# Expert scatters whose empty slots write a spare row of their own tile, and a new instruction order

**Trace summary.** How to read it: one execution, slowest core, us unless ns; L and a number is a source line. 1 busy time by engine, 2 the same in 40 slices (tenths; PEclk the granted TensorE clock), 3 DMA queues, 4 the chain that set the end, 5 groups by cost and what they waited for, 6 DMA issues and landing times.

```text
span 543.5 us, 7472 instructions
## 1 busy us (share of the span) xinstructions
PE 505.8 (93%) x2480; PEld 383.8 (71%) x2480; DVE 358.6 (66%) x734; ACT 293.7 (54%) x575; POOL 275.8 (51%) x207
## 2 busy tenths in 40 slices
PE   8987999859999999999987999899999999999993
PEld 5544577646777865768966888777777777777882
DVE  4999987867998679967799979323233242323356
ACT  4868788557877578977573542333334333333220
POOL 0545546636726714473254492646667665563200
PEclk9999999989999999999999999999999999999996
DMA  8800040020302000031700759422232223222148
GB/s 288 343 2 1 1 154 2 39 77 2 138 18 87 30 9 32 0 156 62 261 1 0 239 199 297 113 60 85 81 114 82 68 78 137 87 74 64 39 180 295
DMA packets 19765, 54.27 MB, mean 100 GB/s; under 512 B 3312, under 2 KB 5744, under 8 KB 19728
## 3 DMA queue, kind: packets, MB, share of 16 engines
q1 hardware_dynamic: 15216, 41.47, 21.9%
q0 software_dynamic: 4512, 12.33, 7.7%
HBM read 36.09 MB, written 17.70 MB: 99 GB/s over the span
## 4 chain that ended last, share of the span: by engine, by line
PE 67%; DVE 15%; ACT 7%; DMA 4%; issue 3%; POOL 2%; SPq 1%; DVEq 0%; POOLq 0%; ACTq 0%
PE bank L275 46%; PE bank L437 9%; PE bank L350 2%; PE bank L496 2%; PE bank L469 2%; DMA y_rows<-m_y,dest 1%; DMA ga<-y_rows 1%; DVE fe L1025 1%; PE bank L357 1%; DVE tk L968 1%; DVE bn L872 1%; PE bank L339 1%; DMA xg<-xn_rows,tab 1%; DMA w_vec<-in_vec 1%; DVE m L966 1%
## 5 line engine op out<-in xcount | busy, mean ns | idle before, releaser
L1208 DVE TENSOR_TENSOR m_h<-m_h,bank 128x176 f32<-128x176 f32 x47 | 15.9, 338 | 93.9 <-ACT m_h L784 93.9
L1359 POOL DMA_INDIRECT y_rows<-m_y,dest x47 | 46.6, 992 | 52.8 <-DMA y_rows<-m_y,dest 29.0
L275 PE MATMUL bank<-mw,m_xt 128*128 x188 | 65.4, 470 | 0.9 <-issue 0.9
L275 PE MATMUL bank<-yhr,wsg_h 128*128 128x512 f32 x128 | 56.1, 438 | 3.3 <-DVE hs L1084 1.7
L1350 POOL DMA_INDIRECT xg<-xn_rows,tab x47 | 46.1, 981 | 20.1 <-issue 9.2
L275 PE MATMUL bank<-hyr,wsg_h 128*128 128x512 f32 x128 | 50.2, 392 | 0.0
L275 PE MATMUL bank<-yhr,wsg_l 128*128 128x512 f32 x128 | 50.1, 392 | 0.0
L275 PE MATMUL bank<-mw,m_ht 88*128 x188 | 48.4, 379 | 0.0
L275 PE MATMUL bank<-fe,w_qkv 128*128 128x512 f32 x96 | 44.5, 595 | 1.9 <-ACT fc L646 1.9
L275 PEld LDWEIGHTS bank<-mw,m_ht 88*128 88x128 f32 x188 | 35.3, 190 | 11.2 <-issue 0.3
L275 PEld LDWEIGHTS bank<-mw,m_xt 128*128 128x128 f32 x188 | 32.3, 190 | 14.2 <-issue 2.5
(11 more groups left out here) (240 smaller groups left out, 1427.1 us busy)
## 6 DMA issues: line engine op xcount, KB each, us to landing
mw<-in_gu SPq DMA_DIRECT2D x16, 352.0 KB
ga<-y_rows SPq DMA_DIRECT2D x8, 512.0 KB, 7.3
mw<-in_dn SPq DMA_DIRECT2D x16, 176.0 KB
wsg_w<-in_wsg SPq DMA_DIRECT2D x4, 512.0 KB, 14.3
spilled_r<-fb SPq DMA_DIRECT2D x4, 512.0 KB, 3.2
spilled_x<-fa SPq DMA_DIRECT2D x4, 512.0 KB, 2.7
xn_rows<-fg SPq DMA_DIRECT2D x4, 512.0 KB, 3.3
hx<-spilled_x SPq DMA_DIRECT2D x4, 512.0 KB, 4.7
```

The costliest lines, as they stand in the source:

```text
L275: mm = e.matmul(o, a, b, start=n == 0, stop=n == len(terms) - 1)
L1208: e.tensor_tensor(m_h[j % 3][:, :], m_h[j % 3][:, :], ps("ju", j)[:, 176:352], ALU.mult).then_inc(s["jh"], 1)
L1359: e.indirect_dma_start(out=y_d, out_offset=bass.IndirectOffsetOnAxis(ap=dest[:, j:j + 1], axis=0), in_=m_y[j % 3][:, :], in_offset=None).t ...
```

**Old kernel.**

| | us |
|---|---|
| median of the runs | 546.76 |
| profiled execution | 545.26 |
| its span | 543.5 |
| TensorE matmul busy | 505.8 (93%) |
| VectorE busy | 358.6 (66%) |
| ScalarE busy | 293.7 (54%) |
| GpSimd busy | 275.8 (51%) |

**Computes.**

```python
x = x + L0_attention(layernorm(x)) + L0_top32_gene_ffn(layernorm(x))
xn = layernorm(x)
# dense: attention with cumulative sums, then SwiGLU 256 -> 1024 -> 256
# routed: 16 experts of inner width 176, the best 2 for each token
scores = softmax(xn @ gate_w.T)
topk_w, topk_idx = top_k(scores, 2)
y = sum over the 2 of  topk_w * (silu(g) * u) @ w_down[e],   g, u = xn @ w_gate_up[e]
# shared expert: SwiGLU 256 -> 352 -> 256
x = x + L1_attention(xn) + y + shared(xn)
```

**Modification.** Slots without a token in tile j now write row j of `y_rows`, which has 48 spare rows ahead (`TW`) where it had one; the table of rows is made by one VectorE instruction more. The scatters count on three semaphores in turn, no scatter waits for the one before, and a result buffer is written again once its own scatter, three tiles earlier, has landed. The last batch's rows are stored in two transfers, each after its half of the last add. Some semaphores are shared. The lists of all five engines are in another order; the idle fillers that TensorE runs (`awake`) are 35 matmul calls where they were 31.

```diff
-        xn_d = nc.dram_tensor("xn_rows", (1 + NB * T, D), F32).ap()
-        y_d = nc.dram_tensor("y_rows", (1 + 2 * NB * T, D), F32).ap()
+        xn_d = nc.dram_tensor("xn_rows", (TW + NB * T, D), F32).ap()
+        y_d = nc.dram_tensor("y_rows", (TW + 2 * NB * T, D), F32).ap()
+        def scattered(j):
+            return d_my[j % 3], 16 * (j // 3 + 1)
...
-                e.tensor_tensor(dest[:, :], tab[:, :], rowv[:, TW:2 * TW], ALU.add).then_inc(s["rt"], 1)
+                e.tensor_tensor(rowv[:, TW:2 * TW], tab[:, :], rowv[:, TW:2 * TW], ALU.add).then_inc(s["rt"], 1)
+                q.wait_ge(s["rt"], 24)
+                e.tensor_tensor(dest[:, :], rowv[:, TW:2 * TW], iota[:, 0:TW], ALU.max).then_inc(s["rt"], 1)
...
             def jout(j):
                 if j > 2:
-                    q.wait_ge(d_my, 16 * (j - 2))
+                    q.wait_ge(*scattered(j - 3))
...
             def yput(j):
-                q.wait_ge(s["rt"], 24)
-                if j:
-                    q.wait_ge(d_my, 16 * j)
+                q.wait_ge(s["rt"], 25)
                 q.wait_ge(s["jy"], j + 1)
                 e.indirect_dma_start(out=y_d, out_offset=bass.IndirectOffsetOnAxis(ap=dest[:, j:j + 1], axis=0),
-                                     in_=m_y[j % 3][:, :], in_offset=None).then_inc(d_my, 16)
+                                     in_=m_y[j % 3][:, :], in_offset=None).then_inc(d_my[j % 3], 16)
...
             def yload(b, k):
-                q.wait_ge(d_my, 16 * TILES)
-                r = 1 + (k * NB + b) * T
+                for j in range(TILES - 3, TILES):
+                    q.wait_ge(*scattered(j))
+                r = TW + (k * NB + b) * T
...
+            def lasth(h):
+                q.wait_ge(s["od"], 2 * NB - 1 + h)
+                o = out[NB - 1].rearrange("(i p) d -> p i d", p=P)
+                e.dma_start(o[:, 2 * h:2 * h + 2, :], rows_[1][:, 2 * h:2 * h + 2, :]).then_inc(d_out, 16)
```

The end of TensorE's list, from the last tile on:

```diff
-            xdown(45, 0); dgate(3, 7, 3); xdown(46, 4); dup(3, 7, 1); dgate(3, 8, 2); dup(3, 8, 5); ddown(3, 6, 6, 7); dgate(3, 9, 0); ddown(3, 7, 6, 7)
-            dup(3, 9, 3); dgate(3, 10, 1); ddown(3, 8, 6, 7); ddown(3, 9, 6, 7); dup(3, 10, 4); ddown(3, 10, 6, 7)
+            xdown(45, 4); xdown(46, 2); ddown(3, 5, 6, 7); dgate(3, 7, 0); dup(3, 7, 1); dgate(3, 8, 3); dup(3, 8, 5); ddown(3, 6, 6, 7); dgate(3, 9, 4)
+            dup(3, 9, 2); ddown(3, 7, 6, 7); dgate(3, 10, 0); ddown(3, 8, 6, 7); dup(3, 10, 1); ddown(3, 9, 6, 7); ddown(3, 10, 6, 7)
```

More of the change, by code:

```diff
@@ L202, in build @@
         d_mw = d_stage[0:2]
-        d_xg, d_my = [sem(f"d_xg{n}") for n in range(3)], sem("d_my")
-        d_pad = sem("d_pad")
+        d_xg, d_my = ([sem(f"d_{m}{n}") for n in range(3)] for m in ("xg", "my"))
         d_ga = [sem(f"d_ga{n}") for n in range(2 * NB)]
         d_park = [sem(f"d_park{n}") for n in range(2)]
-        xn_d = nc.dram_tensor("xn_rows", (1 + NB * T, D), F32).ap()
-        y_d = nc.dram_tensor("y_rows", (1 + 2 * NB * T, D), F32).ap()
+        xn_d = nc.dram_tensor("xn_rows", (TW + NB * T, D), F32).ap()
+        y_d = nc.dram_tensor("y_rows", (TW + 2 * NB * T, D), F32).ap()
         xs_d, ys_d, rs_d = (nc.dram_tensor(n, (NB, P, 1024), F32).ap() for n in ("spilled_x", "spilled_y", "spilled_r"))
@@ L508, in tensor @@
[L508 to L511, removed]
@@ new lines, in tensor @@
+            turnr(0, 1, 1); awake(2); emturn(1, 1, 5); turn2(0, 1, 1); qproj2(0, 0, 3); qproj2(0, 1, 5); qproj(1, 1, 0); emturn(1, 2, 1); express(1, 1)
+            meanq(0, 2); gates(0, 0); emturn(1, 3, 1); express(1, 2); express(1, 3); kproj2(0, 0, 2); ffn(1, 0, 3); kproj2(0, 1, 1); ffn(1, 1, 5)
+            ffn(1, 2, 0); dgate(0, 0, 4); ffn(1, 3, 3); dup(0, 0, 5); meank(0, 0); oproj(1, 0, 3); oproj(1, 1, 4); vproj2(0, 0, 5); vproj2(0, 1, 0)
+            dgate(0, 1, 2); ddown(0, 0, 6, 7); dup(0, 1, 1); turnr(1, 0, 3); turnr(1, 1, 4); dgate(0, 2, 5); qproj2(1, 0, 3); qproj2(1, 1, 0)
@@ new lines, in tensor @@
+            turn2(1, 0, 4); turn2(1, 1, 2); dup(0, 2, 1); meanq(1, 4); gates(1, 2); kproj2(1, 0, 5); kproj2(1, 1, 1); meank(1, 2); vproj2(1, 0, 4)
+            ddown(0, 1, 6, 7); vproj2(1, 1, 3); dgate(0, 3, 0); turn1(2, 0, 2); dup(0, 3, 5); logits(2, 0, 1); ddown(0, 2, 6, 7); logits(2, 1, 4)
+            turn1(2, 1, 3); dgate(0, 4, 2); kproj(2, 0, 3); logits(2, 2, 0); logits(2, 3, 1); dup(0, 4, 4); dgate(0, 5, 5); ddown(0, 3, 6, 7)
+            emturn(2, 0, 3); dup(0, 5, 2); dgate(0, 6, 4); kproj(2, 1, 0); dup(0, 6, 5); express(2, 0, 3); ddown(0, 4, 6, 7); vproj(2, 0, 2)
@@ new lines, in tensor @@
+            dgate(0, 7, 0); ddown(0, 5, 6, 7); emturn(2, 1, 1); vproj(2, 1, 4); emturn(2, 2, 1); qproj(2, 0, 5); express(2, 1); express(2, 2)
+            ddown(0, 6, 6, 7); qproj(2, 1, 1); dup(0, 7, 0); turn1(3, 0, 2); dgate(0, 8, 4); logits(3, 0, 2); emturn(2, 3, 0); logits(3, 1, 5)
+            dup(0, 8, 4); dgate(0, 9, 2); express(2, 3); turn1(3, 1, 0); ddown(0, 7, 6, 7); ffn(2, 0, 4); ffn(2, 1, 1); ffn(2, 2, 0); logits(3, 2, 3)
+            kproj(3, 0, 5); ffn(2, 3, 4); kproj(3, 1, 2); oproj(2, 0, 1); dup(0, 9, 0); dgate(0, 10, 5); oproj(2, 1, 4); dup(0, 10, 1); emturn(3, 0, 0)
@@ new lines, in tensor @@
+            vproj(3, 0, 2); ddown(0, 8, 6, 7); logits(3, 3, 4); vproj(3, 1, 3); express(3, 0, 0); emturn(3, 1, 2); ddown(0, 9, 6, 7); qproj(3, 0, 5)
+            dgate(1, 0, 2); qproj(3, 1, 3); express(3, 1); ddown(0, 10, 6, 7); turnr(2, 0, 1); dup(1, 0, 4); emturn(3, 2, 5); turnr(2, 1, 3)
+            dgate(1, 1, 2); dup(1, 1, 1); express(3, 2); turn2(2, 0, 4); emturn(3, 3, 5); qproj2(2, 0, 3); turn2(2, 1, 2); express(3, 3); gates(2, 1)
+            ffn(3, 0, 5); qproj2(2, 1, 4); ffn(3, 1, 2); ffn(3, 2, 0); ffn(3, 3, 5); oproj(3, 0, 1); meanq(2, 2); dgate(1, 2, 0); ddown(1, 0, 6, 7)
@@ new lines, in tensor @@
+            oproj(3, 1, 5); kproj2(2, 0, 2); kproj2(2, 1, 3); dup(1, 2, 4); ddown(1, 1, 6, 7); meank(2, 1); dgate(1, 3, 5); vproj2(2, 0, 0)
+            dup(1, 3, 4); ddown(1, 2, 6, 7); dgate(1, 4, 1); vproj2(2, 1, 2); dup(1, 4, 3); turn2(3, 0, 5); turn2(3, 1, 4); dgate(1, 5, 0)
+            ddown(1, 3, 6, 7); gates(3, 1); dup(1, 5, 2); turnr(3, 0, 5); turnr(3, 1, 3); ddown(1, 4, 6, 7); dgate(1, 6, 4); dup(1, 6, 0); route1(1)
+            dgate(1, 7, 2); qproj2(3, 0, 5); dup(1, 7, 4); qproj2(3, 1, 3); ddown(1, 5, 6, 7); ddown(1, 6, 6, 7); meanq(3, 0); dgate(1, 8, 0)
@@ new lines, in tensor @@
+            dup(1, 8, 1); kproj2(3, 0, 5); kproj2(3, 1, 3); dgate(1, 9, 2); ddown(1, 7, 6, 7); dup(1, 9, 4); routed(0, 0); dgate(1, 10, 1)
+            ddown(1, 8, 6, 7); dup(1, 10, 2); meank(3, 4); dgate(2, 0, 1); ddown(1, 9, 6, 7); routed(1); dup(2, 0, 2); vproj2(3, 0, 4); routed(2)
+            dgate(2, 1, 1); ddown(1, 10, 6, 7); vproj2(3, 1, 5); dup(2, 1, 3); dgate(2, 2, 2); dup(2, 2, 4); ddown(2, 0, 6, 7); dgate(2, 3, 1)
+            ddown(2, 1, 6, 7); dup(2, 3, 3); dgate(2, 4, 2); routed(3); ddown(2, 2, 6, 7); dup(2, 4, 4); dgate(2, 5, 1); dup(2, 5, 5); ddown(2, 3, 6, 7)
@@ new lines, in tensor @@
+            route2(3); dgate(2, 6, 2); ddown(2, 4, 6, 7); dup(2, 6, 4); dgate(2, 7, 1); ddown(2, 5, 6, 7); routed(4); dup(2, 7, 5); dgate(2, 8, 2)
+            dup(2, 8, 4); routed(5); dgate(2, 9, 3); ddown(2, 6, 6, 7); ddown(2, 7, 6, 7); routed(6); dup(2, 9, 1); routed(7); dgate(2, 10, 5)
+            ddown(2, 8, 6, 7); dup(2, 10, 2); dgate(3, 0, 4); dup(3, 0, 3); dgate(3, 1, 0); ddown(2, 9, 6, 7); xturn(0, 1); ddown(2, 10, 6, 7)
+            dup(3, 1, 5); xturn(1, 2); xup(0, 4); dgate(3, 2, 1); xturn(2, 3); hturn(0, 0); xup(1, 4); ddown(3, 0, 6, 7); dup(3, 2, 2); xturn(3, 3)
@@ new lines, in tensor @@
+            hturn(1, 5); xup(2, 0); xdown(0, 4); xturn(4, 1); hturn(2, 3); xup(3, 2); xdown(1, 5); xturn(5, 0); hturn(3, 1); xup(4, 3); xdown(2, 2)
+            xturn(6, 4); hturn(4, 0); xup(5, 5); ddown(3, 1, 6, 7); xdown(3, 1); xturn(7, 3); hturn(5, 2); xup(6, 4); dgate(3, 3, 0); xdown(4, 5)
+            xturn(8, 3); hturn(6, 4); xup(7, 1); xdown(5, 3); xturn(9, 2); hturn(7, 4); xup(8, 1); xdown(6, 5); xturn(10, 2); hturn(8, 3); xup(9, 4)
+            dup(3, 3, 1); xdown(7, 0); xturn(11, 3); hturn(9, 2); xup(10, 4); xdown(8, 5); xturn(12, 0); hturn(10, 3); xup(11, 1); xdown(9, 4)
@@ new lines, in tensor @@
+            xturn(13, 5); hturn(11, 0); xup(12, 2); xdown(10, 3); xturn(14, 1); hturn(12, 4); xup(13, 5); xdown(11, 0); xturn(15, 2); hturn(13, 3)
+            xup(14, 1); ddown(3, 2, 6, 7); xdown(12, 5); xturn(16, 4); hturn(14, 1); dgate(3, 4, 2); xup(15, 0); xdown(13, 3); xturn(17, 5)
+            hturn(15, 4); xup(16, 1); xdown(14, 0); xturn(18, 3); hturn(16, 5); xup(17, 2); xdown(15, 1); xturn(19, 3); hturn(17, 4); xup(18, 5)
+            dup(3, 4, 2); xdown(16, 0); xturn(20, 3); hturn(18, 5); xup(19, 2); ddown(3, 3, 6, 7); xdown(17, 3); xturn(21, 4); hturn(19, 5); xup(20, 2)
@@ new lines, in tensor @@
```

(96 more changed lines are left out.)

199 lines of the change are left out of this document (55 added, 144 removed).

**Outcome.** New time over old: 0.9703, so faster.

The changed kernel takes 529.76 us (median of four runs, 529.46 to 531.50) against 546.27 us before; the ratio is 0.9703, with a 95% interval of 0.968 to 0.9726. 16.5 us went, where 6 to 7 were forecast. The profiled execution of after is its slowest run, 531.5 us with a span of 529.7 us, so the two spans are only 13.8 us apart.

What follows compares the result with a forecast made beforehand. TensorE was taken to bound the kernel, the scatters' wait delaying only the end. 546.8 less 5 (last wait and slow matmuls), 0.7 (early store) and 1 (earlier idle time) gave 540.0 us, range 532 to 546.

Steps and rivals of the forecast that it cites:

- TensorE's idle time ahead of the tiles: Other 16 us or so of TensorE idle before 120 us: rearranged, direction unknown, 1 us gain with several us of spread.
- delays no matmul there: Expert phase: TensorE busy 30.00 of 30 us, so the scatters' wait for each other delays no matmul, only the end.
- The tail: Path to the end after the last scatter: some 5 us back of 5.9, plus 0.7 from storing half the rows early.
- TensorE's last wait and the slow matmuls behind it: At the end: 4.4 us wait for hs1r, then 12 matmuls in 2.94 us against 1.42; some 5 of 5.9 us return.
- the last store: At the end: storing half of the last rows early gains under 1 us, 0.7 in the sum.
- The way in which it could have ended slower: Expert phase: TensorE waits for GpSimd's gathers and scatters, losing 30% of 30 us; costs 9 us, time 549; slower 0.11.

**Why the prediction was wrong.**

**What failed was one term of the sum: TensorE's idle time ahead of the tiles, put at 1 us of gain.** The forecast counted some 16 us of idle time before 120 us, said that the new order rearranges it, and that the direction could not be told. The idle time there was 17.5 us before and is 8.6 after. With freed scatters, the new order of the tiles and the old order of all engines up to the routing (334 us) the kernel took 541.0 us; with the new order there too it takes 529.76. So the term was worth 11.2 us, two thirds of the 16.5 that went.

**The main cause: the new order ahead of the tiles keeps TensorE busier, and it does so whether scatters wait or not.** The first 120 us, before and then after (us, then matmul busy time, weight loads, VectorE, ScalarE, GpSimd, granted clock, DMA share, GB/s):

```profile
0.00:120.00 120.00, 102.47 (x430) 68.14 (x430) 99.28 (x223) 84.94 (x156) 56.82 (x36) 0.99 0.28 103
```

```profile
0.00:120.00 120.00, 111.41 (x478) 76.01 (x479) 99.14 (x232) 92.80 (x167) 66.03 (x40) 0.99 0.29 103
```

Before has the old order and waiting scatters, after the new order and freed ones. The three experiments with the old order in this stretch and freed scatters have 104.3, 104.3 and 106.2 us of matmul time there; the three with the new order and waiting scatters have 112.4, 112.7 and 111.4. Some of it is the four added idle fillers. Compared by equal TensorE work (each matmul at its usual price, fillers at nothing, 463 us in all) the changed kernel is 4.9 us ahead at a work of 100, near 145 us, and two kernels with the same order up to there and waiting scatters are 7.6 and 8.4 ahead. At a work of 260, just ahead of the tiles, these three are 8.2, 9.7 and 10.2 ahead. So most of this time is won 200 us before the first scatter. One piece can be named: TensorE waited 5.4 us for the third batch's first normalised rows from 115 to 120 us. This wait stands at 5.4 us in all four kernels with the old order there, and is 0.9 us at most in the four with the new one, where more second-layer work of the first two batches stands ahead of the third batch's start.

**The freed scatters let that gain reach the end.** The new order comes to the tiles later: the first gather is issued at 349.2 us instead of 342.2, the first scatter 15.5 us later than before, and more of the dense work is done by then. With the one wait put back into the changed kernel the 46 steps from the first scatter to the last took 157.1 us instead of 130.9, TensorE waited 11.2 us for gathers that stood behind waiting scatters, and the kernel took 555.75 us. It was still 8.6 us ahead of before at a work of 380, and 7.7 behind at 440.

**What the prediction said of that wait holds for the old order alone.** It said that the scatters' wait for each other "delays no matmul there", as TensorE was busy 30.00 of 30 us. With freed scatters and the old lists the kernel took 543.57 us, 2.85 less than before, and the tiles 159.1 us from the first scatter to the last, as with the wait (159.6). So the wait did not set the pace of before. It forbids a closer order: with the wait the same tiles that now take 2.85 us a step took 3.42.

**Of what was tried, neither half does it alone.** The new order ahead of the tiles, with waiting scatters and the old order behind, stood 10.2 us earlier than before at a work of 260, and lost all of it where the tiles began: TensorE waited 5.2 us for the routing's operands, and 5.6 us before its first product with the experts' weights, which the new order loads later. It took 552.75 us. These waits stand where the two orders were joined, so the run does not show that the gain needs freed scatters.

**The tail was sized rightly, in part by luck.** Some 5 us were expected from TensorE's last wait and the slow matmuls behind it, and 0.7 from the last store. The part from a work of 455 us to the end took 20.5 us before and 14.9 after, 5.6 less; the wait for `hs1r` fell from 4.4 to 1.5 us, and the last 12 matmuls took 1.7 us where they took 2.9. The last store landed in 2.2 us instead of 2.9, as it moves 256 KB instead of 512. But in the old order the scatters' wait was not what held `hs1r`: with freed scatters and the old lists TensorE still waited 4.2 us for it, and with freed scatters and the new order of the tiles 1.2. The way from the last scatter's issue to the end stayed at 25.0 us, where it was 25.6. What got shorter lies ahead of it: from the last expert product to the first load of the scattered rows it took 10.3 us before (512.3 to 522.6) and 6.6 after (501.3 to 507.9).

**The way in which it could have ended slower did not come.** TensorE was to wait for gathers and scatters among denser tiles. It was busy 30.00 of 30 us from 390 to 420 us, as before; of the gain 2.5 us were given back among the tiles, by equal work, and not 9. With the wait put back this way did open.

**Reading busy shares.** The Trainium skill, page "Perfetto Trace Analysis", section "Identifying the Most-Contended Engine", says that TensorE's matmul busy share is a poor measure of how near a kernel is to its limit. These two traces neither bear that out nor contradict it: the sum of matmul busy time hardly moved (505.8 and 507.5 us) while the span fell by 13.8, so the share rose from 93% to 96%, and that of weight loads alike, from 71% to 73%.

**The price of a step.** A scatter takes about 0.99 us on GpSimd and lands at a median of 2.6 us from its start (2.4 at least). The Trainium skill, page "DMA: Bandwidth & Descriptors", section "Anatomy of one DMA — SWDGE (gpsimd) path", gives such a transfer a fixed part of about 2.0 us, most of it the target memory's receipt. The trace's 2.4 us at least, for 128 rows of 1 KB, agrees with a large fixed part; no run here splits it.

**What stays open.** Apart from the wait of 5.4 us, which moves of the new order bring the 11.2 us was not taken apart: joining the two orders inside this stretch, at 150 and at 200 us, left them at different places and made waits of their own (550.1 and 543.1 us). The clock has a share that can't be fixed: it was 0.95 to 0.96 from 100 to 180 us before, 0.93 to 0.97 in the profiled run of after, and 1.00 there in one run with the same lists. An order made for waiting scatters that keeps this gain was not tried, so whether it needs the freed scatters at all is open.

**What to carry to other kernels.**

Idle time of the engine that bounds a kernel is what a new order can win, wherever it lies. Where the direction can't be told from the trace, the term deserves a range as wide as the idle time, and a search for the longest wait in it: here 17.5 us were idle, and a single wait of 5.4 us went. A wait that costs little in one order may forbid another: the freed scatters brought 2.85 us with the old lists, the new lists lost 9.3 us with waiting scatters, and together they brought 16.5; judge them together. An engine that is 100% busy in a stretch does not settle this, for its list was made with the wait in place. When two orders are compared by a hybrid, cut where both have done the same work, or the seam makes the result.

**What the runs showed of the hardware.**

With the wait put back in the new order a scatter step took 3.42 us on average, and the shortest 2.7 us. 35 of 47 scatters were held by the landing of the one before, 54.3 us in all; gathers share GpSimd's queue and stood behind the waiting scatter, and TensorE waited 11.2 us for them. Where the old order was joined to the new one just ahead of the tiles, TensorE stood for 5.2 and 5.6 us, and after each of these waits its granted clock was 0.50, the lower of its two levels (1.2 of 2.4 GHz): from 332.0 to 338.5 and from 355.0 to 358.0 us. It was 1.00 again from 365 to 372 us. The kernel before has 1.00 from 300 to 510 us, and no such wait there.
